# Stage two of a routed vision layer: results turned back one tile later instead of two, rows turned behind the first down-product

**Trace summary.** The page is one execution under the profiler, slowest core; times in us unless marked ns, Lnnn a source line. Parts: engine busy times, 40 slices in busy tenths (PEclk is TensorE's granted clock), DMA queues, the critical chain, the costliest instruction groups (busy, mean ns, idle before and its releaser), DMA issues.

```text
span 972.5 us, 19308 instructions
## 1 busy us (share of the span) xinstructions
PE 847.3 (87%) x4381; PEld 631.8 (65%) x4381; DVE 783.8 (81%) x3175; ACT 493.5 (51%) x1170; POOL 672.6 (69%) x1075
## 2 busy tenths in 40 slices
PE   4999899998998888999899711999999999999994
PEld 2666666666665665666566501888888888888883
DVE  4788888887887977888788872788899888999883
ACT  2433333334333333333333271787777877778773
POOL 0358877787777877778777873276676666766666
PEclk9999999999999999999999865999999999999998
DMA  6433343334333343333340408577777777677760
GB/s 233 144 121 128 137 155 129 127 130 159 129 127 128 128 161 125 122 129 126 136 155 28 161 23 232 177 261 248 244 241 247 256 239 244 231 238 257 247 238 22
DMA packets 67960, 164.40 MB, mean 169 GB/s; under 512 B 10297, under 2 KB 42887, under 8 KB 54592
## 3 DMA queue, kind: packets, MB, share of 16 engines
q1 hardware_dynamic: 53856, 137.23, 40.8%
q0 software_dynamic: 13344, 26.26, 8.6%
q10 hardware_dynamic: 704, 0.37, 0.1%
HBM read 78.02 MB, written 29.62 MB: 111 GB/s over the span
## 4 chain that ended last, share of the span: by engine, by line
PE 38%; POOL 27%; issue 24%; DVE 3%; ACT 2%; DMA 2%; POOLq 1%; DVEq 0%; ACTq 0%; SPq 0%
POOL lists L1121 11%; POOL rs L1105 7%; PE ps_o L500 4%; PE ps_o L503 4%; PE ps_o L501 4%; POOL ve L1105 4%; PE ps_bu L503 3%; PE ps_bu L500 3%; PE ps_bu L501 3%; PE ps_h L512 3%; PE ps_h L522 2%; POOL nm L1105 2%; PE ps_ht L500 1%; PE ps_ut L500 1%; PE ps_ut L503 1%
## 5 line engine op out<-in xcount | busy, mean ns | idle before, releaser
L1208 POOL DMA_INDIRECT out<-xm,place_i x220 | 238.9, 1086 | 138.0 <-issue 94.1
L1121 POOL DMA_INDIRECT lists<-rows,dest x197 | 198.2, 1006 | 94.0 <-issue 94.0
L608 ACT ACTIVATE u_b<-ps_ht,nmr,rs 128x128 f32<-128x128 f32 x197 | 74.3, 457 | 305.6 <-POOL nmr L1105 305.6
L447 PE MATMUL ps_h<-xm,wm 128*128 128x512 f32 x392 | 188.6, 609 | 0.0
L1083 DVE TENSOR_TENSOR hidden<-xm,hidden 128x512 fp32r<-128x512 f32 x220 | 151.8, 690 | 15.1 <-ACT xm L677 12.5
L1105 POOL TENSOR_TENSOR rs<-ve,half_t 128x8 f32<-128x8 f32 (+3 forms) x100 | 133.0, 1330 | 3.9
L447 PEld LDWEIGHTS ps_h<-xm,wm 128*128 128x128 f32 x392 | 67.9, 193 | 50.0 <-issue 50.0
L984 DVE SCALAR_TENSOR_TENSOR decayed<-states,lam,ps_bu 128x256 f32<-128x256 f32 x196 | 92.1, 470 | 1.7 <-issue 1.4
L717 DVE TENSOR_TENSOR u_t<-ps_ut,u_t 128x512 fp32r<-128x512 f32 (+1 forms) x50 | 34.1, 682 | 73.7 <-ACT u_t L626 73.7
L406 PE MATMUL ps_o<-rhs_v,v_t 128*128 128x134 f32 x394 | 80.3, 286 | 8.7 <-DVE states L992 8.2
L406 PEld LDWEIGHTS ps_o<-rhs_v,v_t 128*128 128x128 f32 x394 | 63.9, 193 | 35.5 <-DVE states L992 18.2
(11 more groups left out here) (184 smaller groups left out, 2079.1 us busy)
## 6 DMA issues: line engine op xcount, KB each, us to landing
w_t<-w_all SPq DMA_DIRECT2D x55, 1024.0 KB, 5.0
xm<-x_main SPq DMA_DIRECT2D x49, 1024.0 KB
xm<-lists SPq DMA_DIRECT2D x55, 264.0 KB, 3.9
xt<-x_tail SPq DMA_DIRECT2D x49, 152.0 KB
out<-xm,place_i POOLq DMA_INDIRECT x220
lists<-rows,dest POOLq DMA_INDIRECT x197, 2.4
xm<-w SPq DMA_DIRECT2D x2, 1536.0 KB, 9.4
lists<-filler SPq DMA_DIRECT2D x7, 264.0 KB, 4.6
```

The costliest lines, as they stand in the source:

```text
L447: pe.matmul(ps_h[:], wm[:, c, :], xm[:, XSLOT[q], c, :], start=(c == 0), stop=False)
L1121: pool.indirect_dma_start(out=lists, out_offset=bass.IndirectOffsetOnAxis(ap=dest[:, qs, t:t + 1], axis=0), in_=rows[:, qs, t, 0:LISTED], ...
L1208: pool.indirect_dma_start(out=out, out_offset=bass.IndirectOffsetOnAxis(ap=place_i[:, v, j:j + 1], axis=0), in_=res[:, v, j, :], in_offset ...
```

**Starting point.**

| What | us |
|---|---|
| time, median of 3 runs (972.26 to 973.67) | 973.15 |
| span of the profiled execution | 972.5 |
| stage two, TensorE busy in 700 to 900 us | 200.0 of 200 |
| DVE, ScalarE, GpSimd busy in 700 to 800 us | 90.2, 79.5, 68.3 |
| TensorE's granted clock in 620 to 950 us | 1.00 |
| combining instructions of two neighbouring tiles start at | 760.36, 766.79 |

**Reference program.**

```python
expert_in = jnp.einsum('bnd,bnec->ebcd', x, dispatch)
xn = _layernorm(expert_in, gamma)
hidden = jax.nn.gelu(jnp.einsum('ebcd,edh->ebch', xn, w1), approximate=False)
expert_out = jnp.einsum('ebch,ehd->ebcd', hidden, w2)
out = jnp.einsum('ebcd,bnec->bnd', expert_out, combine)
h = h + out          # d = 128, h = 512, e = 6
```

**Modification.**

`back` and `combine` of tile k-1, no longer of tile k-2, stand in tile k: `back` behind the second chunk of up-products, `combine` behind the first subtraction. `copy_y` of tile k-1 moves to the head of tile k on ScalarE. `turn` of tile k+1 moves behind the first chunk of down-products. The four combining instructions each raise the semaphore `combined` (so counts are TJ = 4 a tile), `turn(k+1)` waits for all four of tile k-1, and the last tile's four scatters each wait for one of them. DVE's normalising of the rows of tile k+2 is dealt out anew among the chunks, and `combine` waits until the scatters of tile k-5 have landed, no longer those of k-3.

```diff
@@ -366,7 +366,7 @@
                     load_weights(v, w_from)
                 if not (isinstance(k, int) and k >= NT - 2):
 
-                    wait(sp, combined, k + (3 - V))
+                    wait(sp, combined, TJ * (k + (3 - V)))
                     load_rows((v + 2) % V, rows_from)
 
             for_tiles(sp, load_tile)
@@ -507,7 +507,7 @@
 
                 pe.wait_ge(xn_ready, k + 1)
                 wait(pe, xtl_ready, k)
-                wait(pe, combined, k - 2)
+                wait(pe, combined, TJ * (k - 1))
                 for j in range(TJ):
                     last = pe.transpose(ps_xt[:, j * 128:(j + 1) * 128], xn[:, j, :], ident)
                 last.then_inc(xt_ready, 1)
@@ -516,8 +516,8 @@
 
 
                 pe.wait_ge(yt_copied, k + 1)
-                if isinstance(k, int) and k >= NT - 2:
-                    pe.wait_ge(combined, k)
+                wait(pe, xtl_ready, min(k + 2, NT) if isinstance(k, int) else k + 2)
+                wait(pe, combined, TJ * k)
                 for j in range(TJ):
                     last = pe.transpose(ps_y[:, j * 128:(j + 1) * 128], y_t[:, j * 128:(j + 1) * 128], ident)
                 last.then_inc(y_ready, 1)
@@ -535,26 +535,27 @@
                 pe.wait_ge(w_tile_landed[v], landed)
 
                 pe.wait_ge(xth_ready, k + 1)
-                first_layer(k, v, [0])
-                if not (isinstance(k, int) and k < 2):
-                    back(k - 2)
-                first_layer(k, v, [1])
-
-            def tile(k, v, i=None):
-                first_layer(k, v, range(2, FC))
-                if not (isinstance(k, int) and k == NT - 1):
-                    turn(k + 1)
-                else:
-                    back(k - 1)
+                first_layer(k, v, [0, 1])
+
+            def down(k, v, chunks):
                 w = w_t[:, SLOT3[v]]
                 y = ps_yt[SLOT3[v]]
-
-                wait(pe, yt_copied, k - 1)
-                for c in range(FC):
+                for c in chunks:
 
                     pe.wait_ge(high_done, k * FC + (c + 1))
                     split_product(y[:], (w[:, 2, c, :], w[:, 3, c, :]), (hidden[:, 0, c, :], hidden[:, 1, c, :]),
                                   c == 0, c == FC - 1, low_done, k * FC + (c + 1)).then_inc(down_done, 1)
+
+            def tile(k, v, i=None):
+                if not (isinstance(k, int) and k < 1):
+                    back(k - 1)
+                first_layer(k, v, range(2, FC))
+
+                wait(pe, yt_copied, k - 1)
+                down(k, v, [0])
+                if not (isinstance(k, int) and k == NT - 1):
+                    turn(k + 1)
+                down(k, v, range(1, FC))
                 if not (isinstance(k, int) and k == NT - 1):
                     begin(k + 1, (v + 1) % V, 16 * ((k + 1) // V + 1) if i is None else
                           i * 16 + (16 if v + 1 < V else 32))
@@ -669,19 +670,16 @@
                 act.activation(y_t, ps_yt[SLOT3[v]][:], ACT.Copy).then_inc(yt_copied, 1)
 
             def tile(k, v, i=None):
+                if not (isinstance(k, int) and k == 0):
+                    copy_y(k - 1, (v - 1) % V)
                 for c in range(FC):
                     act.wait_ge(up_ready, k * FC + (c + 1))
 
                     wait(act, down_done, k * FC + (c + 1 - FC))
                     act.activation(hidden[:, 0, c, :], ps_g[c], ACT.Gelu).then_inc(high_done, 1)
                     act.activation(full[:, c, :], ps_g[c], ACT.Gelu).then_inc(gelu_done, 1)
-                    if c == 1 and isinstance(k, int) and k == NT - 1:
-                        copy_y(k - 1, (v - 1) % V)
                 if not (isinstance(k, int) and k == NT - 1):
                     turned_high(k + 1)
-                if not (isinstance(k, int) and k in (0, NT - 1)):
-                    copy_y(k - 1, (v - 1) % V)
-
 
             act.activation(warm[:], zeros[:, 0:1], ACT.Gelu)
             turned_high(0)
@@ -1063,18 +1061,15 @@
 
             def combine(k, v):
 
-                wait(dve, results_left, k - 2)
+                wait(dve, results_left, k - 4)
                 dve.tensor_copy(place_i[:, v, :], lt[:, v, :, HID + 3]).then_inc(placei_ready, 1)
                 dve.wait_ge(y_ready, k + 1)
                 for j in range(TJ):
-                    last = dve.scalar_tensor_tensor(out=res[:, v, j, :], in0=ps_y[:, j * 128:(j + 1) * 128],
-                                                    scalar=lt[:, v, j, HID + 2:HID + 3], in1=lt[:, v, j, 0:HID],
-                                                    op0=ALU.mult, op1=ALU.add)
-                last.then_inc(combined, 1)
+                    dve.scalar_tensor_tensor(out=res[:, v, j, :], in0=ps_y[:, j * 128:(j + 1) * 128],
+                                             scalar=lt[:, v, j, HID + 2:HID + 3], in1=lt[:, v, j, 0:HID],
+                                             op0=ALU.mult, op1=ALU.add).then_inc(combined, 1)
 
             def tile(k, v, i=None):
-                if not (isinstance(k, int) and k < 2):
-                    combine(k - 2, (v - 2) % V)
                 nv = (v + 2) % V
                 landed = 16 * ((k + 2) // V + 1) if i is None else i * 16 + (16 if v + 2 < V else 32)
                 for c in range(FC):
@@ -1082,16 +1077,15 @@
 
                     dve.tensor_tensor(hidden[:, 1, c, :], full[:, c, :], hidden[:, 0, c, :].bitcast(F32),
                                       ALU.subtract).then_inc(low_done, 1)
-                    if c == 2 and isinstance(k, int) and k == NT - 1:
+                    if c == 0 and not (isinstance(k, int) and k < 1):
                         combine(k - 1, (v - 1) % V)
-                    if c in NORM and not (isinstance(k, int) and k >= NT - 2):
-                        normalise(k + 2, nv, landed, NORM[c])
+                    if c == 2 and not (isinstance(k, int) and k >= NT - 2):
+                        normalise(k + 2, nv, landed, [0])
                 if not (isinstance(k, int) and k == NT - 1):
                     turned_low(k + 1)
                 if not (isinstance(k, int) and k >= NT - 2):
-                    normalise(k + 2, nv, landed, NORM[FC])
-
-            NORM = {1: [0], 2: [1], FC: [2, 3]}
+                    normalise(k + 2, nv, landed, [1, 2, 3])
+
             normalise(0, 0, 16, range(TJ))
             turned_low(0)
             normalise(1, 1, 16, range(TJ))
@@ -1201,10 +1195,14 @@
 
 
             def store_tile(k, v, i=0):
+                last = isinstance(k, int) and k == NT - 1
                 pool.wait_ge(placei_ready, k + 1)
-                pool.wait_ge(combined, k + 1)
+                if not last:
+                    pool.wait_ge(combined, TJ * (k + 1))
                 pool.sem_inc(pool_passed, 1)
                 for j in range(TJ):
+                    if last:
+                        pool.wait_ge(combined, TJ * k + j + 1)
                     pool.indirect_dma_start(
                         out=out, out_offset=bass.IndirectOffsetOnAxis(ap=place_i[:, v, j:j + 1], axis=0),
                         in_=res[:, v, j, :], in_offset=None,
```

**Outcome.** The kernel now needs 0.53% more time.

The changed kernel takes 979.44 us (977.27 to 979.84, 5 runs) against 973.67 us (972.26 to 974.59, 5 runs): ratio 1.0053, 95% interval 1.0040 to 1.0066. It is slower by about half a per cent. The profiled execution's span went from 972.5 to 978.0 us. TensorE's granted clock in 620 to 950 us is 1.00 in both.

What follows compares the result with a forecast made beforehand. TensorE was taken as the limit in stage two, 6.43 us a tile. The kernel before at 973.15, plus 6.9 for the wait, minus 4.2 at the end, gave about 975.8; predicted 975.5 us, between 967.5 and 981.5.

Steps and rivals of the forecast that it cites:

- The direction and the path: In stage two `turn` newly waits for all four combining instructions of the tile before; slower 0.48, same 0.22, faster 0.30.
- the signal: Between the last combining instruction and `turn`: 0.05 us, from about 3.45 to 3.50 after chunk 0's third up-product.
- The cost of the wait: TensorE's wait in `turn` in stage two: 0.13 us a tile, over 53 tiles +6.9 us.
- the other theory: From the experiments, no chance given: the signal isn't late; `turn`'s waits, or its place between two down-products, cost by themselves.
- the late start: In `turn`, transposes that start late also take longer, 0.66 us against 0.60.
- The gain at the end: Behind the last tile: a tile is combined 5.0 us earlier, less about 0.8 for gaps, so -4.2 us.
- gaps of GpSimd: At the end, between scatters: gaps that the backlog had hidden take about 0.8 us of the 5.0 us gain.
- the scatters by quarter of the last tile: At the end: the quarters add little, since GpSimd is still busy with the tile before.
- The strongest way to the other side: In `turn`: combining finishes 0.1 us sooner than counted, `turn` never waits, only the end changes; time about 969 us.

**Why the time rose, and what the prediction had right and wrong.**

**The main cause.** TensorE paces stage two, and in the changed kernel it waits in every tile for the vector engine's combining. With a lag of one, the vector engine makes the low part of chunk 0, casts the places and combines the tile before (1.12 us for four instructions); only then may TensorE overwrite the bank that it combined from with the transposes of the next rows. The combining ends at 766.96, TensorE's weight load starts at 767.07 instead of 766.74, and the transposes at 767.11 instead of 766.97. The tile grows from 6.40 to 6.56 us. With two of the four combining instructions left out and everything else in place, the kernel took 971.92 us against 975.14 for the kernel before, the tile fell to 6.43 us, and the wait was gone. With the transposes moved behind the first down-product and the lag of two kept, it took 974.65 us against 974.59: that move alone is free.

**The direction and the path: right, by a thin margin.** The prediction named this wait, the instructions that make it up, and where TensorE meets it. It counted that the combining ends 3.45 us after the third up-product of chunk 0; it is 3.43 (763.53 to 766.96). It counted that TensorE is there at 3.44; it is (766.74 + 0.23 - 763.53). So the combining ends just ahead of TensorE's turn, and with the 0.05 us that the prediction gave the signal the wait would have been 0.04. That there is a real loss hangs on what comes behind the combining, and there the prediction was short.

**The cost of the wait: a little small, from two misses that partly cancel.** The prediction allowed 0.05 us from the end of the combining to the transposes; here 0.15 pass. The signal alone does take 0.05: with the transposes one chunk further back, the product that waits for its low part starts 0.04 to 0.05 after the vector engine's subtraction ends (763.53 to 763.57). In `turn` TensorE's sequencer still has a waiting instruction of its own behind the signal (51 ns at 767.0, ahead of the load at 767.07), and then the weight load ahead of the first transpose. So the other theory was right in this: the waits of `turn` do cost, but only once the signal is late; with half of the combining left out they stand where they did and cost nothing. On the other side, the prediction let the late start lengthen the transposes by 0.06 us, and the product behind them came only 0.03 later than usual (0.38 us behind their start, 767.11 to 767.49, against 0.35 in the kernel before, 762.24 to 762.59). Together the tile lost 0.16 us and not 0.13. Over 53 tiles that is 8.5 us instead of 6.9; the last tile's third up-product comes 8.6 later (959.99 instead of 951.38). In the five last tiles each loses about 0.09, for there the Gelu starts 0.08 sooner behind its product (below).

**The gain at the end: mis-sized.** It was put at 4.2 us: results combined 5.0 us earlier, less 0.8 for gaps of GpSimd. From the third up-product of the last tile's chunk 0 to the last scatter it is 14.84 us (959.99 to 974.83), before 17.90 (951.38 to 969.28): 3.1 us are won. These are the rows of the kernel before, then of the changed kernel (the combining is that of the last tile but two, the scatter at 954.25 its first; counted back from the end, with four scatters a tile):

```profile
951.38 0.39 PE L503 MATMUL ps_ht<-xn_t,w_t 128*128 128x512 f32 x1
...
952.25 1.12 DVE L1070 SCALAR_TENSOR_TENSOR xm<-ps_h,xm 128x128 f32<-128x128 f32 x4 [1.26 <-PE ps_h L522]
...
954.25 1.35 POOL L1208 DMA_INDIRECT out<-xm,place_i  x1 [1.22 <-issue]
...
957.98 0.51 PE L503 MATMUL ps_rank<-hidden,w_t 128*128 128x512 f32 x1 [0.23 <-DVE hidden L1083]
```

```profile
955.74 1.12 DVE L1068 SCALAR_TENSOR_TENSOR xm<-ps_h,xm 128x128 f32<-128x128 f32 x4
...
959.99 0.39 PE L503 MATMUL ps_ht<-xn_t,w_t 128*128 128x512 f32 x1
```

The combining is indeed 5.1 us earlier: it ends 3.13 us ahead of that up-product (956.86), before 1.99 behind it (953.37). But its first scatter starts 2.35 us behind the combining (959.21) instead of 0.88 (954.25), and the last twelve scatters take 15.62 us from the first start to the last instead of 15.03. So 2.1 us are lost to GpSimd, where the prediction gave 0.8 without a row for it. Of the 3.1 us won, 1.1 come ahead of TensorE's last product, which is 5.50 us behind the up-product instead of 6.60: in the kernel before, TensorE turns back the results of two tiles there instead of one, and waits twice. The other 2.0 come behind it.

GpSimd has been late since a pause in the middle of the stage. Here is the scatter behind it, in the kernel before and in the changed kernel:

```profile
803.71 0.97 POOL L1208 DMA_INDIRECT out<-xm,place_i  x1 [1.53 <-issue]
```

```profile
803.55 0.97 POOL L1206 DMA_INDIRECT out<-xm,place_i  x1 [1.80 <-issue]
```

The kernel before is back in step within two tiles. The changed kernel starts each tile's scatters 0.87 us behind the combining up to the pause and 2.35 behind it from there on: of the four scatters two now last 2.0 and 1.3 to 1.4 us instead of 0.97, so that four take the whole 6.5 us of a tile. No run shows the end with GpSimd in step and without a pause: with half of the combining left out it is in step until it pauses for 1.62 us in the last tile but one. That the scatters by quarter of the last tile win little, since GpSimd is still busy with the tile before, was predicted and is so: the last tile is combined at 968.38, and its first scatter runs at 971.00.

**The sum.** Predicted were 975.5 us in a range of 967.5 to 981.5, and slower as the likeliest outcome with a chance of 0.48. The time is 979.44, 3.9 more. The two mis-sized terms, 1.6 us more waiting and 1.1 less gain, make up 2.7 of it. Another 0.5 is the kernel before, which has 973.67 us over five runs and not 973.15, and 0.3 was taken off the sum of 975.8; the rest is less than runs of one kernel differ by. Loss and gain as measured, 8.5 and 3.1, agree with the 5.5 us by which the span grew. The strongest way to the other side, that the combining ends 0.1 us sooner than counted and `turn` never waits, didn't happen; the kernel with half of the combining comes nearest to it, 3.2 us below the kernel before, where the prediction put 4.2.

**What two further moves showed.** With the transposes one chunk further back (and the normalising behind the last subtraction) the kernel took 988.14 us: the third product of chunk 1 then waits for its low part, which the vector engine makes behind the combining. With the cast behind the combining instead of ahead of it, it took 976.45 us: 0.07 us less stand in the chain, and the transposes come 0.29 us behind the product instead of 0.37.

**What to carry to other kernels.**

A shorter lag between producing and consuming a result won less than a tile's delay at the end here, and cost its slack in every tile: count how long the helper engine's chain is from its start to the signal, and from the signal to the first instruction that waited, to a few hundredths of a microsecond, before giving up slack on the engine that sets the pace. When moving an instruction on an in-order engine, look also at what now stands behind it; here the low part of the next chunk. A gain at the end has to be checked against the queue of the last engine: results that come early to an engine that is behind win little.

**What the runs showed of the hardware.**

**A wait costs more than its length.** When TensorE runs on, the weight load of the transposes starts 0.23 us ahead of them, beside the product before (768.43 and 768.66 in the kernel before). When it waits, the load starts at 767.07 and the transposes at 767.11, and the next product follows after 0.38 instead of 0.35. Where the third product of a chunk waited (`turn` one chunk further back), the transposes behind it came 0.34 later instead of 0.23: 0.11 on top of the wait's own 0.25. In the last tile of the changed kernel a third product waits for its low part too, and the next one comes 0.34 behind it (963.99 to 964.33). That the lost head start of the load is the reason fits these rows and was not tried by itself. The Trainium skill, page "TensorE: Matmul & The Clock Gate", section "Architectural detail: the array is 16× 32×32, not 1× 128×128", says that TensorE's queue can pull weight loads ahead of products in flight; the loads 0.23 ahead agree, and so does the missing lead after a wait.

**Scatters and the vector engine's subtractions.** A scatter of GpSimd lasts 0.97 us at the end, with the vector engine idle, and 2.00 when it starts at the end of the combining, where a subtraction has just begun (956.90, 963.38). In these traces it depends on whether a subtraction is running when the scatter starts. In the changed kernel a scatter that starts within one ends 0.84 to 0.85 us after that subtraction, or the next one, ends (106 of 107 such scatters); here 759.27 and 760.12. In the kernel before, the scatter at 764.10 starts 0.11 ahead of a subtraction and lasts 0.97 us, though the whole subtraction runs beside it:

```profile
758.58 0.69 DVE L1078 TENSOR_TENSOR hidden<-xm,hidden 128x512 fp32r<-128x512 f32 x1 [1.31 <-ACT xm L680]
758.73 1.39 POOL L1206 DMA_INDIRECT out<-xm,place_i  x1 [0.30 <-issue]
```

```profile
764.10 0.97 POOL L1208 DMA_INDIRECT out<-xm,place_i  x1 [0.30 <-issue]
764.21 0.69 DVE L1083 TENSOR_TENSOR hidden<-xm,hidden 128x512 fp32r<-128x512 f32 x1
```

The Trainium skill, page "GPSIMD Engine Reference", section "1. Specifications", says that GpSimd shares its SBUF interfaces with the vector engine and contends with instructions of two SBUF inputs; the subtractions are of that kind, and the trace agrees for the scatters that start within one (2.00 against 0.97), not for the one that starts ahead of it. No run here changed the subtractions alone, so that this is the reason is not shown.

**A pause of GpSimd at the same count.** In all six traces GpSimd idles for 1.5 to 1.9 us between its 113th and its 114th scatter (803.71 in the kernel before, 803.55 in the changed one, 799.51 with half of the combining). Two of them have another such pause 100 scatters later (1.62 us at 960.09 with half of the combining, 1.79 at 974.65 with `turn` one chunk further back). What GpSimd waits for there, no row names.

**The Gelu's start.** In the loop's tiles ScalarE starts the first Gelu 0.51 us after the start of the product that it waits for (763.53 to 764.04), in the last five tiles 0.43 (947.01 to 947.44), and the kernel before has the same two numbers (765.92 to 766.43, 951.38 to 951.81):

```profile
947.01 0.39 PE L503 MATMUL ps_ht<-xn_t,w_t 128*128 128x512 f32 x1
...
947.44 0.60 ACT L679 ACTIVATE hidden<-ps_ht 128x512 fp32r<-128x512 f32 x1
```

The last tiles are unrolled and wait on constants, those of the loop on a register's value. That this makes the 0.08 us was not tried.
